# A gated decoder layer on eight cores: the feed-forward net as 16-bit products, passes moved between engines, and new orders

## The chip, the cores and the metric

The kernel runs on all eight NeuronCores of one Trainium2 chip. Each core has five engines with a queue of instructions each: TensorE (PE: matrix products; PEld: its weight loads), VectorE (DVE), ScalarE (ACT), GpSimd (POOL) and SyncE (SP, which only issues DMAs here). A queue is worked off in order; between engines, semaphores set the order. Each core has 4 of the 32 batches and all the weights, and no core waits for another. The metric is the device time in microseconds (us) of the slowest core.

## The reference, cut to what matters

All inputs and outputs are 32-bit floats; a batch has 128 tokens of 256 features. `_ln` is a layer norm with gain and bias, `_layernorm` one without.

```python
def _L0_xattn_ref(x, encoder_output, ...):            # 16 heads of 16, inner width 1024
    a = _mha(x, x, x, s_wq, ..., tgt_mask);            x = _ln(x + a, ln1_g, ln1_b)
    a = _mha(x, encoder_output, encoder_output, c_wq, ..., src_mask); x = _ln(x + a, ln2_g, ln2_b)
    f = relu(x @ ff_w1 + ff_b1) @ ff_w2 + ff_b2
    return _ln(x + f, ln3_g, ln3_b)
def _weight_quant(w):                                  # ternary
    scale = 1.0 / clip(mean(abs(w)), 1e-05);           return clip(round(w * scale), -1.0, 1.0) / scale
def _act_quant(x):                                     # 8 bits, a scale for each token
    scale = 127.0 / clip(max(abs(x), axis=-1, keepdims=True), 1e-05)
    return clip(round(x * scale), -128.0, 127.0) / scale
def _L0_ffn_ref(x, w_gate, w_up, w_down):              # _bitlinear: product of the two quantised
    return _bitlinear(silu(_bitlinear(x, w_gate)) * _bitlinear(x, w_up), w_down)

x = x + tanh(g_xattn[0]) * _L0_xattn_ref(_layernorm(x), ctx_1024, masks, ...)
x = x + tanh(g_ffn[0]) * _L0_ffn_ref(_layernorm(x), w_gate, w_up, w_down)
```

## The kernel before

A core works on its 4 batches as two groups (0 and 1) of two batches. A group goes through: `Ap` (norm, transposition `T`, projections `Q`, `K`, `V`), self-attention `A`, `Bp` and attention `B` to the context, the feed-forward net `C`, and the ternary net `E`. Steps of group 0 and group 1 are interleaved. Each engine has a list of steps written out by hand (`ORDER`), such as `0:C.F.1.0`: group 0, net `C`, step `F`, batch 1, half 0; `set` marks preparations that run once. `FILL` gives for some steps a number of filler products (128 x 512, L678) that TensorE runs ahead of the step's own and whose result is overwritten. Three PSUM banks `lin_A`, `lin_B`, `lin_C` serve all steps but the attention's own; `BANK` says which step uses which, and a step in a bank waits until the one before it there has been read.

**Attention.** Queries and keys are split into a high and a low 16-bit part and written into `stk` by DMAs of the SP queue (`inQ`, `inK`, L625: four for each); the upper 64 rows of each of the four `stk` are cleared once by VectorE (`set.zero`, L1092). `smax` forms the scores of four heads, and VectorE takes the row maxima (L1174). After the fourth, VectorE splits the 16 maxima of a row into two parts (L1182, L1184); step `M` transposes both on TensorE (L820) and ScalarE copies them (L1019); `scores` forms the transposed scores less the maxima in `st`. ScalarE takes the exponential twice, in 32 bits (L1012) and in 16 (L1014), and GpSimd the difference of the two, `elo` (L1408). `values` waits for the whole of `elo` and multiplies with the values, `O` transposes the result (copied by VectorE, L584), and `W` projects it.

**Feed-forward net.** For each batch `C.T` transposes the input (ScalarE copies it, L580); two steps `F` each form four 128-column blocks, each a 16-bit bias product (L711) and two 32-bit products (L701), and are evacuated with the relu by ScalarE (half 0, L580) or VectorE (half 1, L582); `F2` waits for both halves and runs eight 32-bit products of 256 columns (L701). `w1` and `w2` are loaded by SP straight into place.

**Ternary net.** The three matrices are loaded into `late`; ScalarE takes the mean of the absolute values (`abs`, L975) and scales and rounds (`scale`, L979); VectorE clips in two passes (`clip`, L1122 and L1123). For each batch: `norm` and the small steps of `quant` on VectorE, the quantisation itself on ScalarE (L1030), `TQ`, four products `GU` with tanh on ScalarE, the row maximum (`R`, `Q2`, VectorE), the second quantisation in two halves on ScalarE (L1037), two transpositions `DN.k.0` and `DN.k.1` with copies on ScalarE (L1053), and the product `DN.k.2` (L919), after which the output goes out (L1318, SP).

**Front.** GpSimd writes eight constants before the other engines start (`N_FIRST`), the last one the clearing of `brows` (L1362). VectorE splits the bias row (`set.rows`, L1096), SP sends it out to DRAM and back into `brows`, and GpSimd spreads the query and key biases (L1390), for which the first `Q` waits.

Of the kernel before, what the change touches and what calls it, by code (L numbers as in the profile page):

```python
# [28 lines left out]
P = 128  # L29
# [32 lines left out]
EVACUATES = {  # L62
    "T": "ACT", "O": "DVE", "F0": "ACT", "F1": "DVE",
}


def evacuates(step):

    if step[0] in ("Ap", "Bp") and step[1] == "T":
        return EVACUATES["T"]  # L70
    if step[1] == "O":
        return EVACUATES["O"]
    if step[0:2] == ("C", "T"):
# [19 lines left out]
    + [("set", "zero", n) for n in range(2 * NG)] + [("set", "w", n) for n in HEADS_APART] + [("set", "load", n) for n in ("x", "cx", "ln", 2, 4, 6, *range(8, 13))] + [("set", "bv", i) for i in range(2)]  # L93
# [1382 lines left out]
```

## Time and profile before

| what | value |
|---|---|
| median of 3 runs | 185.87 us (185.07 to 186.68) |
| the profiled execution | 186.81 us |
| its span, slowest core (core 3) | 185.0 us |
| spans of the eight cores | 179.9 to 185.0 us |
| TensorE busy, of the span | 156.4 us (85%) |
| VectorE | 125.7 us (68%) |
| ScalarE | 83.3 us (45%) |
| GpSimd | 61.0 us (33%) |

The profile is taken on the slowest core of one execution. Busy times are averages over stretches with different limits; what an edit is worth depends on which wait ends last where it stands. TensorE overlaps products, so the distance from start to start says more than the length of one. TensorE's clock is granted by the chip, and a stretch can run below full speed (1.00).

### The profile page before, as it was taken

The numbers are of one execution on the slowest core, as the hardware profiler recorded it, in microseconds if no ns is written. First come the engines' busy times: TensorE is split into PE (matmuls) and PEld (weight loads), VectorE is DVE, ScalarE is ACT, GpSimd is POOL, SyncE is SP. The second block draws the span as 40 slices with busy tenths as digits, with TensorE's granted clock in tenths as the row PEclk, the third lists the DMA queues.
The fourth block names the chain that finished last, engine by engine and source line by source line (L and its number), as shares of the span: only waits on it lengthen the run. The fifth ranks groups of instructions, "written<-read, shape, count | busy, mean of one in ns | idle before, by whom it ended". The sixth has DMA issues, their size and how long they took to land.

```text
span 185.0 us, 3700 instructions; the slowest of 8 cores (179.9 to 185.0 us)
## 1 busy us (share of the span) xinstructions
PE 156.4 (85%) x1435; PEld 118.3 (64%) x1435; DVE 125.7 (68%) x322; ACT 83.3 (45%) x117; POOL 61.0 (33%) x63
## 2 busy tenths in 40 slices
PE   0267999599799899699897599999999999986783
PEld 0035877368688677477765389889869778842341
DVE  0734386974375878477898952998479887789561
ACT  1413152209665439477851355423632543343561
POOL 7515600004444518743620542845341111011000
PEclk9999999969999999999999999999999999999798
DMA  5636895273249802890019200000000000100001
GB/s 132 186 79 264 127 128 202 57 113 93 76 154 164 367 9 58 250 147 5 0 47 204 94 4 2 4 0 4 0 0 4 0 0 0 34 0 22 6 0 57
DMA packets 8025, 14.29 MB, mean 77 GB/s; under 512 B 1456, under 2 KB 6214, under 8 KB 7369
## 3 DMA queue, kind: packets, MB, share of 16 engines
q1 hardware_dynamic: 7398, 13.92, 30.7%
q10 hardware_dynamic: 611, 0.15, 0.5%
q8 instruction: 11, 0.18, 0.4%
q14 instruction: 5, 0.04, 0.1%
HBM read 9.34 MB, written 0.54 MB: 53 GB/s over the span
## 4 chain that ended last, share of the span: by engine, by line
PE 60%; issue 13%; DVE 12%; ACT 8%; POOL 5%; POOLq 0%; DVEq 0%; ACTq 0%
PE lin_C L701 12%; PE lin_A L701 7%; PE lin_B L701 7%; PE smax L809 3%; PE st L841 3%; PE st L839 3%; ACT ehi L1014 2%; ACT e L1012 2%; PE smax L805 2%; PE lin_B L909 2%; PE lin_A L678 2%; PE smax L802 1%; PE lin_A L909 1%; PE st L834 1%; POOL brows L1362 1%
## 5 line engine op out<-in xcount | busy, mean ns | idle before, releaser
L1408 POOL TENSOR_TENSOR elo<-e,ehi 128x1024 f16<-128x1024 f32 x16 | 34.1, 2129 | 49.1 <-ACT ehi L1014 48.9
L1399 POOL TENSOR_TENSOR lrs<-lve,neghalf 128x1 f32<-128x1 f32 (+1 forms) x18 | 11.4, 634 | 50.6 <-DVE lve L1144 50.4
L839 PE MATMUL st<-stk_Q,stk_K 128*128 128x128 f16 x128 | 16.9, 219 | 0.5 <-ACT ehi L1014 0.5
L1174 DVE TENSOR_REDUCE nm_A<-smax 128x4 f32<-128x512 f32 x16 | 10.6, 687 | 5.4 <-PE smax L809 5.4
L809 PEld LDWEIGHTS smax<-stk_K,stk_Q 128*128 128x128 f16 x128 | 10.4, 102 | 5.1 <-issue 0.8
L1012 ACT ACTIVATE e<-st,xcol 128x1024 f32<-128x1024 f32 x8 | 8.9, 1114 | 10.0 <-PE st L841 10.0
L839 PEld LDWEIGHTS st<-stk_Q,stk_K 128*128 128x128 f16 x128 | 12.5, 98 | 1.2 <-ACT ehi L1014 0.6
L809 PE MATMUL smax<-stk_K,stk_Q 128*128 128x128 f16 x128 | 13.1, 228 | 0.0
L1174 DVE TENSOR_REDUCE nm_B<-smax 128x4 f32<-128x512 f32 x16 | 10.4, 682 | 3.8 <-PE smax L809 3.7
L1012 ACT ACTIVATE e<-st 128x1024 f32<-128x1024 f32 x8 | 8.2, 1025 | 9.2 <-PE st L841 9.2
L678 PE MATMUL lin_B<-identb 128*128 128x512 bf16 x21 | 6.5, 403 | 5.9 <-POOL brows L1362 5.1
L857 PE MATMUL av<-vhi_all,ehi 128*128 128x17 f16 x128 | 11.1, 171 | 0.0
L860 PE MATMUL av<-vhi_all,elo 128*128 128x17 f16 x128 | 11.1, 170 | 0.0
L857 PEld LDWEIGHTS av<-vhi_all,ehi 128*128 128x128 f16 x128 | 10.3, 96 | 0.5
L860 PEld LDWEIGHTS av<-vhi_all,elo 128*128 128x128 f16 x128 | 10.0, 96 | 0.0
L701 PE MATMUL lin_C<-hT_C,w 128*128 128x128 f32 x64 | 9.3, 288 | 0.0
L701 PE MATMUL lin_B<-hT_C,w 128*128 128x128 f32 x64 | 9.3, 288 | 0.0
L802 PE MATMUL smax<-mask_add,ident_huge 128*128 128x512 bf16 x16 | 6.8, 426 | 2.5 <-DVE nm_A L1174 2.5
L1014 ACT ACTIVATE ehi<-st,xcol 128x1024 f16<-128x1024 f32 x8 | 8.9, 1108 | 0.0
L841 PE MATMUL st<-mT_A,head_row 128*128 128x128 bf16 x64 | 8.9, 219 | 0.0
L701 PEld LDWEIGHTS lin_B<-hT_C,w 128*128 128x128 f32 x64 | 8.4, 192 | 0.2
L701 PEld LDWEIGHTS lin_C<-hT_C,w 128*128 128x128 f32 x64 | 8.4, 192 | 0.2
(277 smaller groups left out, 435.0 us busy)
## 6 DMA issues: line engine op xcount, KB each, us to landing
w<-in_ff_w SPq DMA_DIRECT2D x2, 1024.0 KB, 6.7
late<-in_pairs SPq DMA_DIRECT2D x2, 512.0 KB, 5.7
stk_Q<-qk_AQ SPq DMA_DIRECT2D x8, 128.0 KB, 3.7
stk_K<-qk_AK SPq DMA_DIRECT2D x8, 128.0 KB, 4.4
late<-in_w_gate SPq DMA_DIRECT2D x1, 1024.0 KB, 6.4
stk_K<-qk_BK SPq DMA_DIRECT2D x8, 128.0 KB, 4.6
late<-in_w_up SPq DMA_DIRECT2D x1, 1024.0 KB, 6.6
late<-in_w_down SPq DMA_DIRECT2D x1, 1024.0 KB, 9.8
```

Source lines behind the costliest of these rows:

```text
L678: eng.matmul(bank, identb[:, :], identb[:, :].unsqueeze(1).to_broadcast([P, 4, P]), start=True, stop=True)
L701: mm = eng.matmul(dst, lhs(k), rhs(k), start=(start and k == 0), stop=(end and k == n_k - 1))
L809: mm = eng.matmul(bank[:, i * P:(i + 1) * P], stk[g, "Q"][:, h, tok], stk[g, "K"][:, h, tok], start=False, stop=True, skip_group_check=True)
L839: eng.matmul(dst, stk[st_.g, "K"][:, h, tok], stk[st_.g, "Q"][:, h, tok], start=(s == "B"), stop=False, skip_group_check=True)
L841: mm = eng.matmul(dst, head_row[:, h, :], mT[s][:, b, :], start=False, stop=True, skip_group_check=True)
L857: eng.matmul(dst, high_e, vhi[s][st_.g][:, b, h, :], start=True, stop=False, skip_group_check=True)
L860: mm = eng.matmul(dst, low_e, vhi[s][st_.g][:, b, h, :], start=False, stop=True, skip_group_check=True)
L1012: eng.activation(e32[:, (n - 1) % 2, :], st[:, :], ACT.Exp, scale=SCORE, bias=mask)
L1014: eng.activation(ehi[:, (n - 1) % NE, :], st[:, :], ACT.Exp, scale=SCORE, bias=mask).then_inc(st_drained, 1)
L1174: eng.tensor_reduce(nm[s][:, b, 4 * part:4 * part + 4], smax[(turn - 1) % 2][:, :].rearrange("p (h k) -> p h k", h=4), AX_X, ALU.max, nega ...
L1399: eng.tensor_tensor(lrs[n][:, a:b], lve[n][:, a:b], neghalf[:, 0:b - a], ALU.pow).then_inc(ln_rstd[n], 1)
L1408: eng.tensor_tensor(elo[:, (k - 1) % NE, :], e32[:, (k - 1) % 2, :], ehi[:, (k - 1) % NE, :], ALU.subtract).then_inc(elo_ready, 1)
```

## The change

- `C.T` and `F` are evacuated as two 16-bit parts, the high one by ScalarE, the low one by VectorE; `w1` and `w2` are loaded into `late`, and split by ScalarE and VectorE (`set.w.8`, `set.w.9`). Each product of `C` becomes three 16-bit ones (`three`). `F2` starts on the first half.
- The four clearings of `stk` become copies of zeros by ScalarE; the last pass of each clip goes to ScalarE, the first to one pass on VectorE; all copies of `O` go to ScalarE; the first quantisation and half 1 of the second go to VectorE.
- The maxima are transposed once in 32 bits and split afterwards (ScalarE high, VectorE low). `elo` is formed in four parts, and `values` waits for each.
- `DN.k.2` starts after the first of its two transposed halves. The clearing of `brows` is no longer among the constants that everything waits for, and runs over half as many elements.
- `BANK`, `ORDER` and `FILL` are new throughout (59 filler products for 73). `C.T` of group 0 waits for the last clip on ScalarE.

```diff
-    "T": "ACT", "O": "DVE", "F0": "ACT", "F1": "DVE",
+EPARTS = 4
+EVACUATES = {"T": "ACT", "O": "ACT"}
 ORDER = {
     "PE": """
-        0:Ap.T 0:Ap.Q 0:Ap.K 0:set.bv.0 0:Ap.V 0:Bp.V 1:Ap.T 0:Bp.K 1:Ap.K 1:Ap.Q 0:A.smax.0.0
+        0:Ap.T 0:Ap.Q 0:Ap.K 0:Ap.V 0:set.bv.0 1:Ap.T 1:Ap.Q 1:Ap.K 0:set.bv.1 0:A.smax.0.0 0:A.smax.0.1
...
     "ACT": """
-        0:set.w.1 0:set.w.0 0:Ap.T 0:set.w.4 0:Ap.Q 0:set.bv.0 0:Ap.K 0:Ap.V 0:set.w.5 1:Ap.T 0:set.bv.1
+        0:set.zero.0 0:set.zero.1 0:Ap.T 0:set.w.0 0:set.bv.0 0:set.zero.2 0:set.w.1 0:Ap.Q 0:Ap.V
+        0:set.gate 0:Ap.K 1:Ap.T 0:set.zero.3 0:set.bv.1 0:set.w.5 1:Ap.Q 1:Ap.K 0:A.M.0 0:A.scores.0.0
...
     "SP": """
-        0:set.load.x 0:set.rows 0:set.load.4 0:set.load.2 0:set.load.6 0:Ap.inQ 0:Ap.inK 0:set.load.10
+        0:set.rows 0:set.load.2 0:set.load.x 0:set.load.4 0:set.load.6 0:Ap.inQ 0:Ap.inK 0:set.load.8
+        1:Ap.inQ 1:Ap.inK 0:set.load.ln 0:set.load.cx 0:set.bv.0 0:set.bv.1 0:set.load.10 0:set.load.9
+        0:Bp.inK 0:Bp.inQ 0:set.load.11 0:set.load.12 1:Bp.inK 1:Bp.inQ 0:E.DN.0.2 0:E.DN.1.2 1:E.DN.0.2
...
+                    if n in (11, 12):
+                        eng.wait_ge(u_hi[n - 3], 1)
+                        eng.wait_ge(u_lo[n - 3], 1)
+            def three(dst, lhs, rhs, n_k, end=True):
+                for k in range(n_k):
+                    for n, (a, b) in enumerate(((0, 0), (0, 1), (1, 0))):
+                        mm = eng.matmul(dst, lhs(a, k), rhs(b, k), start=False, stop=(end and k == n_k - 1 and n == 2))
+                return mm
...
-                        mm = products(dst, lambda c: w1[:, c, f * P:(f + 1) * P],
-                                      lambda c: hT["C"][:, c, b * P:(b + 1) * P], DC, start=False)
+                        mm = three(dst, lambda q, c: w1[q][:, c, f * P:(f + 1) * P],
+                                   lambda q, c: hT["C"][q][:, c, b * P:(b + 1) * P], DC)
...
-                eng.wait_ge(max_ready[s], G * st_.g + b + 1)
-                eng.transpose(bank[:, :].bitcast(BF16)[:, 0:P], nm2[s][:, b, :], identb[:, :]).then_inc(fill, 1)
+                eng.wait_ge(smax_drained, count("smax", st_.g, (s, "smax", b, 3)))
+                eng.transpose(bank[0:NH, 0:P], nm[s][:, b, :], ident[:, :]).then_inc(fill, 1)
...
-                eng.wait_ge(elo_ready, n)
                 for i in range(8):
+                    if i % (8 // EPARTS) == 0:
+                        eng.wait_ge(elo_ready, (n - 1) * EPARTS + i // (8 // EPARTS) + 1)
...
+                elif what == "zero":
+                    eng.activation(stk[n // 2, "QK"[n % 2]][QROWS:P, :, :].rearrange("p h n -> p (h n)").bitcast(F32).rearrange(
+                        "p (r c) -> p r c", c=QROWS), ident[QROWS:P, 0:QROWS].unsqueeze(1).to_broadcast(
+                        [P - QROWS, NH * T // (2 * QROWS), QROWS]), ACT.Copy).then_inc(u_zero, 1)
...
+                elif what == "clip":
+                    eng.wait_ge(u_clip, n + 1)
+                    eng.activation(ternary[n], raw[10 + n], ACT.Copy, bias=-MAGIC).then_inc(u_ternary, 1)
...
+                elif name == "F":
+                    hi, lo = four_of(st_.step)
+                    eng.wait_ge(high[s], st_.high_value(st_.step))
+                    eng.scalar_tensor_tensor(lo, bank[:, :], 0.0, hi, ALU.max, ALU.subtract).then_inc(drain, 1)
...
+                elif what == "M":
+                    eng.wait_ge(max_hi[s], G * g + b + 1)
+                    eng.tensor_tensor(mT[s][LO:MROWS, b, :], bank[0:NH, 0:P], mT[s][0:NH, b, :],
+                                      ALU.subtract).then_inc(drain, 1)
...
+                    eng.tensor_scalar(q1m[:, k, :], h4[:, k, :], c1[:, k:k + 1], MAGIC, ALU.mult, ALU.add).then_inc(q_ready, 1)
...
+                    eng.tensor_scalar(q2m[:, 512:1024], z2[:, 512:1024], s2[:, 0:1], MAGIC, ALU.mult, ALU.add).then_inc(q2_ready[1], 1)
```

## Rows read from the trace of the kernel before

**Rows 1.** Busy time by stretch: PE, PEld, DVE, ACT, POOL; then clock granted, DMA share, GB/s.

```profile
0.00:35.00 35.00, 23.28 (x98) 16.47 (x98) 18.06 (x40) 10.18 (x19) 12.45 (x27) 1.00 0.63 148
35.00:66.00 31.00, 27.81 (x313) 21.54 (x314) 19.79 (x51) 15.34 (x20) 11.72 (x7) 0.94 0.60 154
66.00:106.00 40.00, 34.45 (x405) 25.30 (x403) 31.47 (x67) 23.49 (x26) 18.16 (x12) 1.00 0.40 93
106.00:163.00 57.00, 56.26 (x547) 47.60 (x548) 42.77 (x128) 24.82 (x37) 17.51 (x16) 1.00 0.01 4
163.00:185.00 22.00, 14.58 (x76) 7.40 (x73) 13.58 (x40) 9.44 (x15) 1.14 (x2) 0.90 0.05 18
```

**Rows 2.** Spans of two cores, with the mean clock granted.

```profile
core 2: 179.9 us, clock 1.000
...
core 3: 185.0 us, clock 0.979
```

**Rows 3.** Busy time by stretch of the filler products (L678) alone.

```profile
35.00:66.00 31.00, 1.99 (x5) 0.55 (x6) 0.94 0.60 154
66.00:106.00 40.00, 10.48 (x38) 3.26 (x38) 1.00 0.40 93
```

**Rows 4.** Timeline of the front: start us, us, engine, line, operation.

```profile
5.10 0.41 DVE L1096 TENSOR_SCALAR e<-e 22x128 f16<-22x128 f32 x1 [5.10 <-POOL brows L1362]
...
15.02 0.40 PE L709 MATMUL lin_C<-level,brows_qk 128*128 128x256 f16 x1 [2.18 <-POOL brows_qk L1390]
...
33.10 0.38 PE L802 MATMUL smax<-mask_add,ident_huge 128*128 128x512 bf16 x1
...
33.49 1.76 DVE L1092 MEMSET stk_K<- 64x2048 f32 x1 [0.38 <-issue]
...
35.29 0.69 DVE L1174 TENSOR_REDUCE nm_A<-smax 128x4 f32<-128x512 f32 x1
```

**Rows 5.** Chain that ended last: a step F, an F2, a ternary last product.

```profile
138.61 0.50 PE lin_B L701 x4
139.17 0.50 PE lin_B L701 x4
...
145.72 3.47 PE lin_C L701 x16
...
157.53 0.87 PE lin_C L919 x8
```

**Rows 6.** Timeline: two attention score products in turn, 128 columns each.

```profile
111.54 0.22 PE L839 MATMUL st<-stk_Q,stk_K 128*128 128x128 f16 x1
...
111.60 0.22 PE L841 MATMUL st<-mT_B,head_row 128*128 128x128 bf16 x1
```

**Rows 7.** Groups by line and engine: busy us, mean ns of one.

```profile
L839 PEld LDWEIGHTS st<-stk_Q,stk_K 128*128 128x128 f16 x128 | 12.5, 98 | 1.2 <-ACT ehi L1014 0.6
...
L1122 DVE TENSOR_SCALAR late<-late 128x2048 f32<-128x2048 f32 x3 | 5.4, 1799 | 0.0
...
L1160 DVE SCALAR_TENSOR_TENSOR qk_AK<-lin_B,qk_AK 128x512 f16<-128x512 f32 x2 | 1.4, 682 | 0.0
...
L584 DVE COPY oT_B<-lin_A 128x256 f32<-128x256 f32 x2 | 0.8, 425 | 1.2 <-PE lin_A L871 1.1
...
L975 ACT ACTIVATE wgT<-late 128x2048 bf16<-128x2048 f32 x1 | 1.9, 1912 | 0.0
...
L580 ACT ACTIVATE hT_C<-lin_A 128x256 f32<-128x256 f32 x4 | 1.5, 384 | 6.3 <-PE lin_A L737 6.3
...
L1399 POOL TENSOR_TENSOR lrs<-lve,neghalf 128x1 f32<-128x1 f32 (+1 forms) x18 | 11.4, 634 | 50.6 <-DVE lve L1144 50.4
```

**Rows 8.** Timeline: an operation of VectorE and a difference on GpSimd start together.

```profile
103.56 2.41 DVE L1221 SCALAR_TENSOR_TENSOR h<-res_B,lrs,ln_all 128x256 f32<-128x256 f32 x1
103.56 2.13 POOL L1408 TENSOR_TENSOR elo<-e,ehi 128x1024 f16<-128x1024 f32 x1
```

**Rows 9.** Timeline of the tail: both halves of Q2 on ScalarE.

```profile
178.31 1.52 ACT L1037 ACTIVATE late<-late,magic_col,s 128x512 f32<-128x512 f32 x2 [0.24 <-DVE s L1311]
```

More of the change, by code:

```diff
@@ L223, in high_lane @@
         return "high_" + step[0][0]
+    if step[0:2] in (("C", "T"), ("C", "F")):
+        return "high_C"
     return None
@@ L273 @@
     + [("POOL", [(s, n, b) for b in range(G)]) for s, n in (("C", "stats"), ("E", "norm"))]
-    + [("ACT", [("E", "quant", b) for b in range(G)])]
 )
@@ L710, in bias @@
                 if tokens:
-                    eng.matmul(dst, brows[:, col:col + P], level[:, 0:tokens], start=True, stop=False)
+                    eng.matmul(dst, brows[:, col:col + P], one16[:, :], start=True, stop=False)
                 else:
-                    eng.matmul(dst, level[:, 0:P], brows[:, col:col + width], start=True, stop=False)
+                    ones_ = eight16 if name == "ff_b2" else level
+                    eng.matmul(dst, ones_[:, 0:P], brows[:, col:col + width], start=True, stop=False)
             def tokens(st_, s, name):
@@ L896, in beside @@
                 if kind == "F2":
[L897 to L898 removed]
+                    eng.wait_ge(*st_.read(("C", "F", k, 0)))
                     if st_.g == 0:
[L900 removed]
+                        eng.wait_ge(u_const, N_CONST)
+                        eng.wait_ge(u_lo[9], 1)
                     bias(bank[:, 0:D], "ff_b2", 0, D, 0)
[L902 to L903 removed]
+                    three(bank[:, 0:D], lambda q, c: fT[q][:, k, c, :], lambda q, c: w2[q][:, c, :], FC // 2, end=False)
+                    eng.wait_ge(*st_.read(("C", "F", k, 1)))
+                    mm = three(bank[:, 0:D], lambda q, c: fT[q][:, k, FC // 2 + c, :], lambda q, c: w2[q][:, FC // 2 + c, :],
+                               FC // 2)
                 if kind == "GU":
@@ L1097, in prepare @@
                     eng.scalar_tensor_tensor(blo, bq, WS, bhi, ALU.mult, ALU.subtract).then_inc(u_split, 1)
+                elif what == "w" and n >= 8:
+                    hi, lo = (part[:, :, :].rearrange("p c n -> p (c n)") for part in (w1, w2)[n - 8])
+                    eng.wait_ge(u_hi[n], 1)
+                    eng.scalar_tensor_tensor(lo, raw[n], WS, hi, ALU.mult, ALU.subtract).then_inc(u_lo[n], 1)
                 elif what == "w":
@@ L1311, in quantised @@
                     eng.tensor_scalar(s2[:, :], r2[:, :], kap[:, k:k + 1], QMAX, ALU.mult, ALU.mult).then_inc(scale2, 1)
+                    eng.wait_ge(scale2, v)
+                    wait(eng, *(st_.full(("E", "DN", k - 1, 1)) if k else st_.full(("E", "DN", G - 1, 1), back=1)))
+                    eng.tensor_scalar(q2m[:, 512:1024], z2[:, 512:1024], s2[:, 0:1], MAGIC, ALU.mult, ALU.add).then_inc(q2_ready[1], 1)
                     eng.tensor_scalar(od[:, k:k + 1], t2[:, :], kd[:, 0:1], None, ALU.mult).then_inc(small2, 1)
@@ L1339, in _ @@
                     feed(st_, *st_.step[1:])
-                elif lane_of(st_.step) and name not in ("M", "scores"):
+                elif lane_of(st_.step) and name != "scores":
                     prep(st_, what[0], name)
```

290 lines of the change are left out of this document (145 added, 145 removed).

## The prediction

> **What bounds the kernel now.** I read first the busy time of each engine by stretch [rows 1], with borders where the work changes kind: the front up to the first attention maxima (0 to 35 us), self-attention of group 0 (35 to 66), the mixed attention (66 to 106), the last attention beside the feed-forward net (106 to 163) and the tail, in which only the ternary net of group 1 is left (163 to 185). TensorE is busy 56.26 of 57 us from 106 to 163: there it is the bound, and work taken from it shortens the stretch. Before that it is not: from 66 to 106 it is busy 34.45 of 40 us, but 10.48 of those are filler products [rows 3] that stand where it would otherwise wait. So about 16 of those 40 us are waits, on chains that pass through VectorE (31.47 of 40 us) and ScalarE (23.49). In the tail every engine waits for the next.
>
> Then the cores [rows 2]: core 2, at full clock throughout, takes 179.9 us, core 3 185.0. Core 3 was granted 0.94 of the clock from 35 to 66 and 0.90 in the tail [rows 1]. The time is that of the slowest core: the profiled execution took 186.81 us, 1.8 more than the span of core 3. The median of the runs shown is 185.87, 0.9 below it.
>
> Last the timeline of the front [rows 4]: VectorE starts at 5.10 us, released by the clearing of `brows`; TensorE waits 2.18 us for the spread query biases at 15.02; the first maxima product runs at 33.10, and the first maximum is taken only at 35.29, since VectorE is still clearing `stk` (1.76 us from 33.49).
>
> **Feed-forward net as 16-bit products.** One 32-bit block of a step `F` (bias and two products, each recorded as two instructions) comes every 139.17 - 138.61 = 0.56 us; the 16 instructions of `F2` take 3.47 us [rows 5]. There are 8 steps `F` of four blocks and 4 steps `F2`. After the change a block is seven 128-column 16-bit products, and `F2` has 24 of 256 columns. The attention scores are such products, each with a fresh stationary matrix: they come 0.055 us apart [rows 6]. The last product of the ternary net has 256 columns: 0.87 us for 8, 0.109 each [rows 5]. So a block falls from 0.56 to 7 x 0.055 = 0.39 and `F2` from 3.47 to 24 x 0.109 = 2.62: 32 x 0.17 + 4 x 0.85 = 8.8 us off TensorE, all of it in the stretch that TensorE bounds.
>
> The weight loads of these products are 98 ns long in the records [rows 7] and lie under the products before them. The Trainium skill, page TensorE: Matmul & The Clock Gate, section Back-to-back issue gap, says that a stream of weight load and 128-column matmul sustains about 81 ns per pair. By that a block would cost 7 x 81 = 567 ns, and the steps `F` would gain nothing. The rows of this kernel's own scores are nearer to the case, and I go by them.
>
> What it costs: every output of `C.T` and `F` is now split, high part on ScalarE, then low part on VectorE, which reads the high part. VectorE gets 8 low parts of `F` at 0.68 (a split of the same shape [rows 7]) and loses 4 evacuations as long: +2.7. It gets 4 of `C.T` at 0.425 (a PSUM operation on 256 columns [rows 7]): +1.7. The quantisation of 256 columns moves to it (3 in this stretch, under 0.43 each, as SBUF is not dearer than PSUM in these rows): +1.3. Half of `Q2` moves too, 2 x 0.68 at most: +1.4. The four copies `O` go to ScalarE: -1.7. Together +5.4, to 48.2 us. TensorE has 56.3 - 8.8 = 47.5 left, before filler: the new list has 12 filler products up to the last `F2` where the old one has 4, each of 512 columns, so four times 0.055: +1.8. The two engines are then level, and neither can be busy all the time. Bounds for the stretch: -8.8 if VectorE follows; 0 if it does no better than the 85% that 48.2 of 57 us is. I take -3.5, for VectorE at 90% (48.2/0.90 = 53.5).
>
> **The front.** Off VectorE go four clearings of 1.76, 7.1 us. They become copies on ScalarE of 2048 columns, 1.91 each by the pass over as many columns [rows 7]: 7.6 us on an engine busy 10.18 of 35. TensorE does two steps fewer before the first maxima (`Bp.V` and `Bp.K` of group 0: 16 instructions of 3.47/16 = 0.22 and two biases, some 3.7 us) and one more (`bv.1`, 0.9). The clearing of `brows` moves behind VectorE's start, so the bias row leaves up to 2.5 us earlier; that is worth at most the 2.18 us for which TensorE waits. The SP queue sends the first bias row ahead of the second half of `x` and of a weight pair; those wait for its two transfers. The second half of `x` is needed at the second norm, whose step also moves behind `Q`. In front of `K`'s high part ScalarE now does `V` and the gates: some 1.1 us, and SP's key transfers wait behind it. The first maximum can move from 35.29 to about 29.5, where the keys land: -5.9 at best. The 3.7 us of moved products come back between 35 and 66, where TensorE has 31 - 27.81 + 1.99 = 5.2 us of waits and filler to take them. If nothing absorbs them, 5.9 - 3.7 leaves -2.2; if the keys land late as well, 0. I take -3.5.
>
> **35 to 106.** VectorE loses 3 of the 6 passes of the clips (5.4 if as long as the pass that stays [rows 7]), the splitting of the maxima before their transposition, and 4 copies `O` (1.7); it gets two low parts of 2048 columns for the weights. Those are not shown; 0.68 for 512 columns gives 2.7 each as the upper bound, and I take 2.3. It gets also one low part for each of the 8 transposed maxima. Splitting after transposition adds a hop: TensorE, ScalarE, VectorE, TensorE. The step behind it is the scores, and the lists put another maxima product between. Behind the wait for the high part in VectorE's queue stand the next reductions of 0.68. ScalarE gets 3 clips, 2 high parts (1.91 each) and 4 copies `O` (0.38 [rows 7]): 11 us over 71 us, in which it was busy 38.8. All stand in the same queue as the exponentials, and each can hold one up. The loads of the two weight matrices move forward in the SP queue; those of `w_up` and `w_down` wait for the low parts. The transfers of the second group's keys are behind that wait, but their own data is later.
>
> The differences in four parts: a whole one takes 2.13 us, so a part at least 0.53. A GpSimd operation on one column takes 0.63 [rows 7], so at most 0.53 + 0.63 = 1.16; near the lower end, as the 0.63 is a power. The values can start 1.5 us earlier and end some 0.3 later. They mostly have other work ahead of them: 0. Something else is worth more: a VectorE operation on 256 columns took 2.41 us when it started together with such a difference [rows 8], as long as that and a little more; behind a part it could lose about a quarter of that. For the whole part I take -2.0; bounds -5 (VectorE's relief in series) and +13 (below).
>
> **Tail by halves.** At 178.31 both halves of `Q2` run on ScalarE in 1.52 us [rows 9]; then they run side by side, and the last product starts on the first half. Off the path: half of that, less the wait for the copies in series, 0.6; and 0.4 for the quantisation without ScalarE. -1.0, bounds 0 and -2.
>
> **Sum.** -3.5 - 2.0 - 3.5 - 1.0 = -10.0: 176.8 against the profiled 186.81, 175.9 against the median. I predict 176.0.
>
> **Rivals.**
> A: VectorE becomes the bound from 106 to 163 and stays at 85%. For it: 48.2 us of work beside 47.5 of TensorE. Against it: its queue has stretches without a gap. The stretch gains 0.3 in place of 3.5: 179.2.
> B: the weight loads are not hidden; each of the seven products of a block takes its 98 ns: 32 x (7 x 0.098 - 0.56) = +4.0, `F2` -3.4, so +0.6 in place of -3.5: 180.1. The 0.055 us of the scores speaks against it. The section of the Trainium skill's page TensorE: Matmul & The Clock Gate quoted above points this way.
> C, slower: ScalarE from 35 to 106. Its new 2048-column passes and copies, with one clearing beside the first attention, come to 3 x 1.91 + 2 x 1.91 + 4 x 0.38 + 1.9 = 13 us. If all stand in series before exponentials: 176.0 + 13 = 189. It decides once more than 12 of the 13 us are exposed. Against it: 32 us without work there, filler around it.
> D, no change: the front gives nothing (keys late), VectorE bounds the late stretch, and a quarter of C's passes are exposed: 0 - 2.0 + 3.3 - 0.3 - 1.0 = 0: 185.9.
> E, better: TensorE's waits become short enough that the clock of no core falls. On core 3 that would give back 0.06 x 31 + 0.10 x 22 = 4.1 us [rows 1]; core 2 shows that it can be so. Against it: eight cores must all escape, and the list leaves new waits. 171.9.
>
> **Chances.** Forecast 0.47, A 0.23, B 0.04, C 0.09, D 0.09, E 0.08. I call it no change within 1% (184.0 to 187.7), about what a measurement of this kernel can tell. Faster: 0.47 + 0.23 + 0.04 + 0.08 = 0.82; same 0.09 (D); slower 0.09 (C). The range 169.5 to 183 leaves out C and D: below it reaches past E by the front's other 2.4 us, above past B by some 3 us of exposed ScalarE work.
>
> **What the new profile would show.** The products of `F` 0.055 us apart and a block near 0.39; `F2` near 2.6. The first maximum near 29.5 to 31 us, with no clearing on VectorE before it. From the first `C.T` to the last `F2`: TensorE below 95%, VectorE above 85%. VectorE operations of 2.4 us beside a difference gone. Step by step the forecast falls if TensorE's wait moves to the low parts (A), blocks take 0.6 or more (B), or the exponentials start behind clips while their scores are ready (C).

## The result, and the profile after

The changed kernel takes 174.68 us in the median (174.33 to 175.54), the kernel before 185.66 beside it: ratio 0.9426, 95% interval 0.9377 to 0.9475. That is 11.0 us less, where 10.0 were forecast. Ratios here and below leave out executions in which the cores of a die ran at a lower clock and took some per cent longer; for zeros_dve two of five are left. The profiled execution took 175.54 us, 1.8 more than the span of its slowest core.

Spans of two cores of the changed kernel, the slowest and the one with the full clock; before, the pair was 185.0 and 179.9 [rows 2]:

```profile
core 0: 173.7 us, clock 0.990
...
core 5: 171.2 us, clock 1.000
```

So the core at full clock gained 8.7 us, and the slowest stands 2.5 us above it in place of 5.1. To see where the 8.7 lie I compare the two full-clock cores (2 before, 5 after) at the same work: the first maximum, the first mixed exponential, the residual of the last `F2`. Instructions by line (durations in ns min/median/max, then first and last start in us), core 2 before:

```profile
L1174 DVE TENSOR_REDUCE nm_A<-smax x16: 680/686/694, 32.2 to 64.8; 128x4 f32<-128x512 f32 x16
...
L1012 ACT ACTIVATE e<-st,xcol x8: 1107/1113/1117, 81.0 to 127.3; 128x1024 f32<-128x1024 f32 x8
...
L1231 DVE TENSOR_TENSOR late<-lin_A,h x2: 424/424/425, 131.0 to 158.1; 128x256 f32<-128x256 f32 x2
```

and core 5 of the changed kernel:

```profile
L1216 DVE TENSOR_REDUCE nm_A<-smax x16: 678/689/692, 29.7 to 64.9; 128x4 f32<-128x512 f32 x16
...
L1050 ACT ACTIVATE e<-st,xcol x8: 1107/1114/1118, 76.6 to 120.5; 128x1024 f32<-128x1024 f32 x8
...
L1268 DVE SCALAR_TENSOR_TENSOR late<-lin_C,h x2: 417/422/426, 122.7 to 146.2; 128x256 f32<-128x256 f32 x2
```

| up to | before | after | gained in this stretch |
|---|---|---|---|
| first maximum | 32.2 | 29.7 | 2.5 |
| first mixed exponential | 81.0 | 76.6 | 1.9 |
| residual of the last F2 | 158.1 | 146.2 | 7.5 |
| end | 179.9 | 171.2 | -3.2 |

The last two belong together: the new order puts the last `F2` ahead of two ternary products (`0:E.GU.1.3`, `1:E.GU.0.0`), a transposition and the first down product of group 0, which then come behind it. From the first mixed exponential on, 4.3 us are gained.

Busy time by stretch on the slowest core (columns as in [rows 1]), where 31, 60 and 105 us stand near the work of 35, 66 and 106 (the first maximum, the transposition ahead of the mixed queries, the first `C.T`), and the late part is cut at 128 and 150. Work has crossed the last border: 13 of the 16 exponentials start before 105 us, where 11 started before 106.

```profile
0.00:31.00 31.00, 17.52 (x74) 12.80 (x74) 12.38 (x35) 16.34 (x22) 11.60 (x29) 0.94 0.72 174
31.00:60.00 29.00, 27.95 (x325) 21.76 (x322) 20.11 (x43) 17.19 (x23) 12.30 (x18) 1.00 0.72 157
60.00:105.00 45.00, 39.41 (x494) 29.44 (x494) 31.28 (x73) 37.19 (x39) 26.01 (x39) 1.00 0.39 83
105.00:149.00 44.00, 41.30 (x530) 34.54 (x533) 37.47 (x115) 17.87 (x31) 15.39 (x25) 1.00 0.01 2
...
106.00:128.00 22.00, 21.79 (x313) 18.89 (x313) 17.25 (x53) 11.26 (x17) 12.22 (x21) 1.00 0.01 3
128.00:150.00 22.00, 19.41 (x219) 15.59 (x218) 20.71 (x68) 6.16 (x12) 2.55 (x6) 1.00 0.00 1
150.00:168.00 18.00, 13.30 (x76) 6.79 (x74) 16.71 (x46) 7.71 (x13) 1.13 (x2) 1.00 0.05 16
```

From the first `C.T` to the last `F2` (105 to 149 us) TensorE is busy 94% and VectorE 85%, where the prediction had below 95 and above 85. The two are not full at the same time. Up to 128 us TensorE is (21.79 of 22), as it was before from 106 to 163. Behind that VectorE is (20.71 of 22, 16.71 of 18), and TensorE's 19.41 hold 2.38 of filler. VectorE's timeline from 127.6 us on names one short wait and then the one for the last product; all between is work in series:

```profile
127.58 0.69 DVE L1328 SCALAR_TENSOR_TENSOR late<-tanhg,lin_A 128x512 f32<-128x512 f32 x1
...
164.78 0.69 DVE L1328 SCALAR_TENSOR_TENSOR late<-tanhg,lin_A 128x512 f32<-128x512 f32 x1 [0.26 <-ACT tanhg L1083]
...
171.07 0.48 DVE L1361 SCALAR_TENSOR_TENSOR late<-lin_B,od,x 128x256 f32<-128x256 f32 x1 [2.37 <-PE lin_B L941]
```

The chain of work that ended last (on core 0, the slowest) shows the new products, and a transfer of 9.19 us, where the chain of the kernel before passed none:

```profile
72.11 9.19 DMA late<-in_w_down
...
106.86 0.34 PE lin_A L715 x6
...
110.84 2.62 PE lin_A L715 x24
```

A block of `F` comes every 0.39 us (107.25 - 106.86 in the next row of that view) and `F2` takes 2.62, against 0.56 and 3.47 [rows 5]. The transfer is that of the down-weights. The second feed-forward matrix used to stay in its place; now it is split, and the down-weights take its place, once VectorE has made the low part.

Timeline of ScalarE around the one exponential of the mixed attention up to 106 us that is late, its scores having ended at 82.64:

```profile
81.32 1.91 ACT L1005 ACTIVATE wdT<-late 128x2048 bf16<-128x2048 f32 x1 [1.27 <-DMA late<-in_w_down]
...
83.23 2.08 ACT L1012 ACTIVATE late<-late,magic_col,sw 128x2048 f32<-128x2048 f32 x1
85.22 1.10 ACT L1050 ACTIVATE e<-st,xcol 128x1024 f32<-128x1024 f32 x1
```

It waits 2.58 us, behind a pass that waits for that transfer and one more; both are passes that the kernel before had too. The other thirteen of the exponentials before 107 us start within 1.0 us of their scores, eleven of them within 0.4.

The wait for the transfer differs from core to core. Timeline of ScalarE on core 5, where the same pass starts without one:

```profile
78.85 1.92 ACT L1005 ACTIVATE wdT<-late 128x2048 bf16<-128x2048 f32 x1
```

From the first to the last mixed exponential, the five cores without this wait (1, 2, 3, 5 and 7) take 43.9 to 44.0 us; cores 4, 6 and 0, whose waits are 0.19, 0.59 and 1.27 us, take 44.3, 44.7 and 45.3. So the transfer costs the slowest core 1.4 us and most cores nothing.

Timeline of the front, TensorE and VectorE:

```profile
14.31 1.03 PE L707 MATMUL lin_C<-hT_A,w_AK 128*128 128x256 f32 x4
...
16.95 0.38 DVE L1135 COPY w_BK<-late 128x256 f32<-128x256 f32 x1 [8.74 <-DMA late<-in_pairs]
...
25.35 1.91 PE L707 MATMUL lin_B<-hT_A,w_AQ 128*128 128x256 f32 x4
...
30.78 3.49 DVE L1216 TENSOR_REDUCE nm_A<-smax 128x4 f32<-128x512 f32 x5 [1.06 <-PE smax L826]
```

There is no clearing on VectorE any more, and the first maximum comes at 30.78 us in place of 35.29 [rows 4]. But VectorE now waits 8.74 us for a weight pair, and four products that take 1.03 us at 14.31 take 1.91 at 25.35: core 0 was granted 0.50 of the clock from 24 to 26 us, and from 0 to 35 us seven of the eight cores have 0.95, core 5 has 1.00. This differs between executions: in the profile of the same kernel run again (after_again) three cores have 0.95 and five 1.00.

### The profile page after: what moved, and what is told of

Same layout as the page of the kernel before. It is cut to its first block, busy times and chain, and to the rows that moved or that the text cites. A ratio compares the mean times of both kernels' runs of the same rounds, so it can differ in the third digit from the quotient of the medians.

```text
span 173.7 us, 3930 instructions; the slowest of 8 cores (170.8 to 173.7 us)
## 1 busy us (share of the span) xinstructions
PE 142.7 (82%) x1512; PEld 107.5 (62%) x1517; DVE 120.0 (69%) x317; ACT 98.3 (57%) x130; POOL 66.4 (38%) x113
## 2 busy tenths in 40 slices
DMA packets 8026, 14.31 MB, mean 82 GB/s; under 512 B 1456, under 2 KB 6214, under 8 KB 7369
## 4 chain that ended last, share of the span: by engine, by line
PE 34%; DVE 18%; issue 15%; ACT 14%; DMA 13%; POOL 3%; SPq 1%; DVEq 0%; POOLq 0%; ACTq 0%
DMA late<-in_w_down 5%; DMA late<-in_pairs 4%; PE lin_B L707 4%; PE lin_A L707 3%; ACT ehi L1052 3%; PE st L856 2%; ACT late L1012 2%; PE st L858 2%; ACT e L1050 2%; PE lin_C L715 2%; PE lin_A L715 2%; DMA brow<-e 2%; PE lin_C L707 2%; POOL lrs L1444 2%; PE lin_B L715 2%
## 5 line engine op out<-in xcount | busy, mean ns | idle before, releaser
L1455 POOL TENSOR_TENSOR elo<-e,ehi 128x256 f16<-128x256 f32 x64 | 41.8, 685 | 39.3 <-ACT ehi L1052 39.3
L1444 POOL TENSOR_TENSOR lrs<-lve,neghalf 128x1 f32<-128x1 f32 (+1 forms) x18 | 10.9, 607 | 42.6 <-DVE lve L1178 42.5
L826 PEld LDWEIGHTS smax<-stk_K,stk_Q 128*128 128x128 f16 x128 | 9.8, 98 | 4.8
L826 PE MATMUL smax<-stk_K,stk_Q 128*128 128x128 f16 x128 | 12.3, 219 | 0.0
L760 PE MATMUL lin_C<-ident,h 128*128 128x128 f32 x16 | 3.0, 317 | 9.7 <-DVE h L1374 8.4
L707 PE MATMUL lin_B<-hT_A,w_AQ 128*128 128x256 f32 x16 | 7.1, 591 | 2.2 <-ACT w_AQ L986 1.4
L760 PEld LDWEIGHTS lin_C<-ident,h 128*128 128x128 f32 x16 | 2.0, 160 | 10.1 <-issue 8.3
L1052 ACT ACTIVATE ehi<-st 128x1024 f16<-128x1024 f32 x8 | 8.2, 1021 | 0.0
L858 PE MATMUL st<-mT_B,head_row 128*128 128x128 bf16 x64 | 8.0, 219 | 0.0
L858 PEld LDWEIGHTS st<-mT_A,head_row 128*128 128x128 bf16 x64 | 6.3, 98 | 1.9
```

What stands on the lines that cost most here:

```text
L707: mm = eng.matmul(dst, lhs(k), rhs(k), start=(start and k == 0), stop=(end and k == n_k - 1))
L826: mm = eng.matmul(bank[:, i * P:(i + 1) * P], stk[g, "Q"][:, h, tok], stk[g, "K"][:, h, tok], start=False, stop=True, skip_group_check=True)
L858: mm = eng.matmul(dst, head_row[:, h, :], mT[s][:, b, :], start=False, stop=True, skip_group_check=True)
L1052: eng.activation(ehi[:, (n - 1) % NE, :], st[:, :], ACT.Exp, scale=SCORE, bias=mask).then_inc(st_drained, 1)
L1444: eng.tensor_tensor(lrs[n][:, a:b], lve[n][:, a:b], neghalf[:, 0:b - a], ALU.pow).then_inc(ln_rstd[n], 1)
L1455: eng.tensor_tensor(elo[:, (k - 1) % NE, at], e32[:, (k - 1) % 2, at], ehi[:, (k - 1) % NE, at], ALU.subtract).then_inc(elo_ready, 1)
```

## Experiments

Theory: TensorE's relief pays in the late stretch until VectorE is level with it; the front pays through VectorE; and what TensorE waits for costs more than the wait, since the granted clock falls behind it. Rivals: TensorE alone sets the late stretch; ScalarE's new passes (C) or the new transfer hold the attention up; each wait costs itself and no more. Every run stands beside runs of the kernel before on its chip, whose medians were 185.8 to 186.6 us. The changed kernel had the ratio 0.9426 and, run again, 0.9412; I compare with 0.942 and take 186 us for 1.

| run | ratio (interval) | us against the changed kernel |
|---|---|---|
| after_again | 0.9412 (0.9357 to 0.9467) | 0 |
| ff_two | 0.9346 (0.9262 to 0.9430) | -1.4 |
| ff_nolo | 0.9175 (0.9095 to 0.9254) | -4.6 |
| ff_four | 0.9768 (0.9688 to 0.9847) | +6.5 |
| quant_act | 0.9601 (0.9503 to 0.9700) | +3.4 |
| zeros_dve | 0.9731 (0.9673 to 0.9790) | +5.8 |
| w5_late | 0.9439 (0.9367 to 0.9512) | +0.4 |
| whole_elo | 0.9535 (0.9484 to 0.9586) | +2.1 |
| clips_dve | 0.9681 (0.9638 to 0.9723) | +4.9 |
| w9_early | 0.9703 (0.9652 to 0.9753) | +5.3 |
| front_keys | 0.9445 (0.9395 to 0.9495) | +0.5 |
| front_fill | 0.9382 (0.9343 to 0.9421) | -0.7 |

> The changed kernel itself, for the comparison with the runs beside it on one chip: a ratio of 0.9426 to the kernel before, within 0.005.

**The late stretch: ff_four, ff_two, ff_nolo.**

```diff
-enumerate(((0, 0), (0, 1), (1, 0)))
+enumerate(((0, 0), (0, 1), (1, 0), (1, 1)))      # ff_four
+enumerate(((0, 0), (0, 1)))                      # ff_two
+enumerate(((0, 0), low))                         # ff_nolo: low is the weights' part
-eng.scalar_tensor_tensor(lo, bank[:, :], 0.0, hi, ALU.max, ALU.subtract)
+eng.memset(lo[0:1, 0:1], 0.0)                    # ff_nolo, C.T alike
```

> The changed kernel with the fourth product (low times low) added in the feed-forward net: TensorE gets 7.0 us more, about what the 16-bit products took from it (8.8), with splits and orders unchanged. By the rate of the prediction (3.5 us gained for 8.8 saved): +2.8, 177.5. Theory V: +2 to +4, 177 to 179, as only the part before 127 us is TensorE's. Rival P, one for one: +7.0, 181.7.

> The changed kernel with two in place of three 16-bit products per chunk of the feed-forward net (the product with the low part on the stationary side is left out, so the output lacks it). TensorE loses 8 steps F x 4 blocks x 2 x 0.055 us = 3.5 and 4 F2 x 8 x 0.109 = 3.5, together 7.0 us; VectorE and all orders stay. Theory V (from about 127 us on VectorE has no gap, so TensorE's time counts only before that, where half of these products lie): 174.7 - 2.5 = 172.2, range 171 to 174. Rival P (TensorE still sets the pace of the late stretch, and the gain came one for one from it): 174.7 - 7.0 = 167.7.

> As the run with two products, but the product left out is the one with the low part of the activations, and VectorE's low parts of C.T (4) and F (8) shrink to one element each (the output lacks that product). TensorE loses the same 7.0 us; VectorE loses 8 x 0.6 + 4 x 0.34 = 6.2 us by their distance in the timeline, less 12 operations of 0.06. Theory V: some 3 to 4 us below the run with two products, near 168.5. Rival P: the same as that run, within 1 us.

Windows of the late stretch, ff_four:

```profile
106.00:128.00 22.00, 22.00 (x315) 20.27 (x313) 14.67 (x44) 10.30 (x15) 9.72 (x17) 1.00 0.01 3
128.00:150.00 22.00, 19.85 (x253) 15.72 (x251) 19.10 (x59) 5.56 (x11) 4.74 (x9) 1.00 0.01 1
```

and ff_two:

```profile
106.00:128.00 22.00, 20.09 (x297) 16.87 (x295) 18.05 (x55) 11.15 (x17) 12.47 (x21) 1.00 0.01 2
128.00:150.00 22.00, 17.15 (x147) 11.09 (x145) 20.77 (x68) 7.06 (x13) 2.83 (x5) 1.00 0.01 1
```

7.0 us more of products cost 6.5 (5.0 to 7.9): nearly one for one, as P had it, and theory V's +2 to +4 is too low. The rate of the prediction (3.5 for 8.8) is no measure here, as its 3.5 was net of 5.4 us of new work on VectorE, which ff_four leaves as it is. 7.0 us less gain only 1.4, which its interval doesn't tell from nothing, nearer to V (-2.5) than to P (-7.0): TensorE falls to 20.09 and 17.15 of 22 us while VectorE has 18.05 and 20.77. With VectorE's low parts gone too, another 3.2 us go, as V had it. So the change brought the two engines level: a load on TensorE is paid nearly in full, a relief of TensorE alone hardly pays, a relief of both does.

**The tail: quant_act.**

```diff
-eng.tensor_scalar(q1m[:, k, :], ..., MAGIC, ALU.mult, ALU.add)       # VectorE
+eng.activation(q1m[:, k, :], ..., ACT.Identity, scale=c1, bias=magic_col)
-eng.tensor_scalar(q2m[:, 512:1024], ..., MAGIC, ALU.mult, ALU.add)   # VectorE
+eng.activation(q2m[:, 512:1024], ..., ACT.Identity, scale=s2, bias=magic_col)
```

> The changed kernel with the quantisation of 256 columns and the second half of Q2 back on ScalarE, as in the kernel before. VectorE loses 4 x 0.27 + 4 x 0.40 = 2.7 us by their distance in the timeline, nearly all of it after 127 us; the second half runs behind the first on ScalarE again. Theory V: the relief outweighs the longer step, -1.0, 173.7 (172.5 to 174.5). The prediction's tail step (halves side by side 0.6, quantisation without the hop 0.4, gained): +1.0, 175.7.

It is slower by 3.4 us (1.5 to 5.2): theory V, by which the relief of VectorE outweighs the longer step, falls. VectorE has 2.7 us less to do and gaps in their place. The slowest core (4) and one with full clock (2), 128 to 150 us:

```profile
core 4 of [0, 1, 2, 3, 4, 5, 6, 7], span 176.5 us
128.00:150.00 22.00, 17.75 (x180) 13.78 (x179) 16.96 (x53) 6.96 (x13) 2.28 (x4) 0.92 0.00 1
```

```profile
core 2 of [0, 1, 2, 3, 4, 5, 6, 7], span 172.6 us
128.00:150.00 22.00, 18.27 (x173) 13.82 (x176) 18.30 (x60) 8.23 (x16) 2.83 (x5) 1.00 0.00 1
```

Core 2 is the earliest of four cores at full clock (172.6 to 175.1 us), and the cores differ from the front on. From the first mixed exponential to the end the four take 97.0 to 97.7 us, core 5 of the changed kernel 94.6: the hop to ScalarE costs 2.4 to 3.1 us at full clock. Core 4, whose clock was 0.92 in this stretch, takes 98.7, so that the lost clock adds 1.0 to 1.7 there.

**The front: zeros_dve.**

```diff
-ACT: 0:set.zero.0 0:set.zero.1 ... 0:set.zero.2 ... 0:set.zero.3
+DVE: 0:Ap.N 0:set.zero.0 ... 0:set.mask 0:set.zero.1 ... 0:set.zero.2 0:set.zero.3 0:A.smax.0.0
```

> The changed kernel with the four clearings of stk back on VectorE as memsets (1.76 us each), at the places they had in the kernel before: one behind the first norm, one behind the mask, two right ahead of the first maximum. The prediction's front step (-3.5 us, of which VectorE's relief is the main part): +3.5, ratio 0.961. Theory H (VectorE idles 8.74 us for a weight pair and 3.13 for the second queries, so two clearings are hidden, and two in front of the first maximum move it from 30.8 to about 33.2): +1.5, ratio 0.950. Rival: all four hidden, 0.9426 +- 0.003.

It costs 5.8 us, more than the theories gave. On core 7 VectorE clears until 34.04, the next maxima product waits 3.71 us for its reduction, and then the clock is at half. Timeline and windows of that core:

```profile
32.28 1.76 DVE L1124 MEMSET stk_K<- 64x2048 f32 x1 [0.38 <-issue]
...
34.83 0.61 PE L821 MATMUL smax<-mask_add,ident_huge 128*128 128x512 bf16 x1 [3.71 <-DVE nm_A L1217]
```

```profile
32.00:34.00 2.00, 0.00 (x0) 0.00 (x0) 1.72 (x1) 0.00 (x0) 0.00 (x0) 0.96 1.10 122
34.00:36.00 2.00, 1.18 (x6) 0.71 (x7) 1.44 (x4) 0.00 (x0) 0.00 (x0) 0.50 0.89 90
36.00:38.00 2.00, 2.00 (x12) 1.15 (x11) 1.56 (x3) 0.00 (x1) 0.00 (x0) 0.50 0.01 1
38.00:40.00 2.00, 2.00 (x13) 1.27 (x12) 1.94 (x5) 0.27 (x1) 0.00 (x0) 0.50 0.05 12
```

From 34 to 40 us it is granted 0.50, which is 1.2 GHz. All eight cores of this run lost clock from 35 to 66 us (0.91 to 0.97); none of the changed kernel did. The first maximum is 3.3 us later than in the changed kernel (34.08 for 30.78), and from it to the first exponential core 7 takes 7.3 us in place of 5.4. Theory H was right on the place, low on the shift (2.4) and left out the clock.

**ScalarE and the transfer: clips_dve, w9_early.**

```diff
-eng.activation(ternary[n], raw[10 + n], ACT.Copy, bias=-MAGIC)            # clips_dve
+eng.tensor_scalar(ternary[n], raw[10 + n], MAGIC, None, ALU.subtract)    # on VectorE
-SP: 0:Bp.inQ 0:set.load.11 0:set.load.12                                 # w9_early
+SP: 0:set.load.11 0:set.load.12 0:Bp.inQ    ACT: 0:set.w.9 0:A.O.1    DVE: 0:A.N.1 0:set.w.9
```

> The changed kernel with the last pass of the three clips (to 16 bits) back on VectorE, right behind its first pass. ScalarE loses 3 x 1.91 = 5.7 us between 71 and 101 us, where it is busy without a gap for long; VectorE gets 3 x 1.8 = 5.4. Rival C of the prediction (ScalarE's passes hold up exponentials): clearly faster, by up to the 2.6 us for which one exponential waits with its scores ready (85.22 us), ratio 0.930. Theory N (the exponentials start within 0.6 us of their scores but for two, so ScalarE's passes lie beside the path, while VectorE's reductions now wait behind 3 us at a time): 0 to +1.5, ratio 0.942 to 0.950.

It is 4.9 us slower. Taking 5.7 us from ScalarE gains nothing; with the exponentials' timeline above, C falls. The loss has two parts. From the first maximum to the end, five cores of this run take 143.9 us; the five of the changed kernel that don't wait for the down-weights take 141.5 or 141.6. These 2.4 us are the price of the move itself, above theory N's 1.5. The other three cores (3, 5 and 7) take 147.0 to 147.7. The slowest (3) shows what they wait for: VectorE, SP, ScalarE, TensorE.

```profile
69.56 1.23 DVE L1156 TENSOR_SCALAR wgT<-late 128x2048 bf16<-128x2048 f32 x1
71.33 2.28 DVE L1130 SCALAR_TENSOR_TENSOR w<-late,w 128x2048 f16<-128x2048 f32 x1
...
73.69 0.33 SPq L602 DMA_DIRECT2D late<-in_w_down  x1
...
83.91 1.91 ACT L1006 ACTIVATE wdT<-late 128x2048 bf16<-128x2048 f32 x1 [2.53 <-DMA late<-in_w_down]
...
86.06 0.56 PE L701 MATMUL lin_C<-rs,ones 128*128 128x1 f32 x2 [2.10 <-ACT wdT L1006]
```

The window of that core from 86 to 88 us:

```profile
86.00:88.00 2.00, 1.94 (x29) 1.42 (x30) 1.24 (x6) 2.00 (x2) 0.00 (x0) 0.50 0.00 0
```

The pass that VectorE got back stands ahead of the low part of the second matrix. The down-weights leave 1.6 us later than at 72.11 and take 10.2 us; ScalarE waits 2.53 us for them in place of 1.27, TensorE 2.10 for ScalarE, and then the clock is at 0.50. So on these three cores the new transfer is on the path, though no clip is. That the later start makes the wait is not shown: on core 1 they leave at 74.20, take 7.2 us, and nothing waits. The transfer takes 6.8 to 7.2 us on the five cores without a wait and 9.2 to 10.2 on the three with one; why it is longer there stays open.

> The changed kernel with the split of the second feed-forward matrix moved forward: ScalarE's high part (63.5 us) in front of the second copy O of group 0, VectorE's low part (69.8 us) behind the second N of group 0, and the transfers of the up- and down-weights ahead of the second mixed queries in the SP queue. The down-weights take the place of that matrix in memory and leave only behind its low part (72.1 us); they take 9.19 us on the chain. Theory T (this new wait is on the path): they leave near 67 us, the exponential that waits at 85.22 starts up to 2.6 us earlier, end -1.5, ratio 0.933. Rival: the wait only fills time that the order of the attention leaves anyway, ratio 0.942 +- 0.003.

This was meant to bring that transfer forward, and doesn't show what it would be worth: the matrix itself lands only at 56.4 us, ScalarE waits 4.43 for it with the attention's copy behind, TensorE 3.48, and the clock falls again. All eight cores wait for it, 2.24 to 5.24 us. Timeline of its core 1, and its window from 58 to 60 us:

```profile
56.37 1.91 ACT L984 ACTIVATE w<-late 128x2048 f16<-128x2048 f32 x1 [4.43 <-DMA late<-in_ff_w]
...
58.69 0.37 PE L730 MATMUL lin_C<-brows,level 128*128 128x256 f16 x1 [3.48 <-ACT oT_A L581]
```

```profile
58.00:60.00 2.00, 1.31 (x4) 1.15 (x5) 0.00 (x0) 2.00 (x4) 0.00 (x0) 0.50 0.11 37
```

On core 3 of the same run TensorE waits nearly as long, and the clock stays at 1.00. Timeline, then its window from 58 to 60 us:

```profile
57.85 0.27 PE L730 MATMUL lin_C<-brows,level 128*128 128x256 f16 x1 [3.41 <-ACT oT_A L581]
```

```profile
58.00:60.00 2.00, 2.00 (x11) 1.77 (x11) 0.90 (x4) 2.00 (x3) 0.00 (x0) 1.00 0.06 25
```

From the first maximum to the first mixed exponential core 3 takes 51.6 us and core 1 53.0, where core 5 of the changed kernel takes 46.9. So 4.7 us are the wait for the matrix without any loss of clock, and the lost clock adds 1.4. Behind that point no core loses to the down-weights any more: all eight take 43.9 or 44.0 us from the first to the last mixed exponential.

**The pieces of the differences: whole_elo.**

```diff
-EPARTS = 4
+EPARTS = 1
```

> The changed kernel with each difference in one piece of 1024 columns (2.13 us) in place of four of 256 (0.685 each, 2.56 together as the pieces overlap). The prediction's step (the values 1.5 us earlier but hidden: 0; VectorE operations of 2.4 us beside a difference gone: up to 2.0): +0 to +2.0, ratio 0.943 to 0.953. Theory L (the values wait on the chain now that TensorE has fewer fillers, and a tail end of 1.5 us shows in several of the 16): +2.5, ratio 0.956. Rival S (shorter in sum, so the four pieces cost GpSimd 0.43 each time): -0.5, ratio 0.940.

2.1 us slower (1.2 to 3.1), just above the top of the prediction's span and below theory L. The long VectorE operations of [rows 8] are back. Timeline of core 4, VectorE and GpSimd:

```profile
92.85 2.13 POOL L1455 TENSOR_TENSOR elo<-e,ehi 128x1024 f16<-128x1024 f32 x1 [4.65 <-ACT ehi L1052]
...
92.98 2.01 DVE L1178 TENSOR_TENSOR lve<-lmv,eps_col 128x1 f32<-128x1 f32 x1
```

This operation on one column, whose median is 0.16 us, ends with the difference (94.99 and 94.98). On each of the eight cores three of the 18 of its kind are long (2.0, 1.2 and 1.05 us on core 4), and all of these end within 0.02 us of the end of a difference. On core 4 the three take 4.3 us together, where 0.5 would be usual. In the changed kernel the longest of that kind is 0.50 us on every core. The four pieces, longer in sum (the group shows 0.685 each), also let the values start earlier. How much of the 2.1 us each of the two makes was not isolated.

**Waits in the front: w5_late, front_keys, front_fill.**

```diff
-DVE: 0:Ap.N 0:set.w.5 0:Ap.Q ... 0:Ap.K 0:set.mask
+DVE: 0:Ap.N 0:Ap.Q ... 0:Ap.K 0:set.w.5 0:set.mask                            # w5_late, front_fill
-ACT: 0:Ap.Q 0:Ap.V 0:set.gate 0:Ap.K
+ACT: 0:Ap.Q 0:Ap.K 0:Ap.V 0:set.gate                                          # front_keys
+DVE: 0:Ap.Q 0:Ap.K 1:Ap.norm 1:Ap.N 0:Ap.V 0:set.w.5    PE: 0:set.bv.0 0:Ap.V   # front_keys
+FILL: 0:Ap.Q=3 0:set.bv.0=5 1:Ap.Q=3                                          # front_fill
```

> The changed kernel with one step moved on VectorE: the spreading of the second pair's key weights (w.5), which waits 8.74 us for its transfer ahead of the low part of the queries, goes behind the low part of the keys. Theory W: the wait is on the path, queries' low part at about 15.2 in place of 17.25 us, first maximum near 28.8 in place of 30.8, end -2.0, ratio 0.932. Rival: the key transfers or the attention's own chain take it back, ratio 0.9426 +- 0.003.

> The changed kernel with four steps reordered in the front: the key's high part on ScalarE ahead of the value's, its low part on VectorE right behind the query's, w.5 behind the value's, and on TensorE the first bias row ahead of the values (it fills the 1.56 us in which they wait for the query's low part). Theory G (TensorE's waits of 1.56 and 1.34 us in the front cost twice: themselves and the clock, which is granted at half from 24 to 27.3 us on seven of eight cores behind them): the key's low part near 17 in place of 21.45 us, first maximum near 28.5 us, clock 1.00 in the front on most cores, end -2.0, ratio 0.931. Rival (the second group's normalisation is later behind the key's low part, and takes the place of the wait): ratio 0.942 +- 0.003.

> The kernel of the run w5_late (ratio 0.9439) with eleven filler products (128x512, 16 bits, result overwritten) on TensorE in the front: 3 ahead of the first queries, 5 ahead of the first bias row, 3 ahead of the second group's queries, into waits of 1.43, 1.22 and 0.78 us that its trace shows there. In that trace two of eight cores were granted half the clock behind these waits (0.50 from 24 to 26 us), and one of them was the slowest, 172.9 us against 169.3 on a core without the loss. Theory G (what a wait of TensorE costs beside itself is the clock behind it): the clock of 0 to 35 us is 1.00 on all cores, the first maximum near 27.5 to 28.5 us on all, the time 1.5 to 2.5 below w5_late, ratio 0.931 to 0.936. Rival (fillers delay the work behind them, or the loss only moves to a later wait): ratio 0.942 to 0.947.

The 8.74-us wait was no loss: without it VectorE waits 7.92 us for the queries' high part.

```profile
16.20 0.69 DVE L1203 SCALAR_TENSOR_TENSOR qk_AQ<-lin_B,qk_AQ 128x512 f16<-128x512 f32 x1 [7.92 <-ACT qk_AQ L1036]
```

In front_keys the keys' low part comes at 20.19 us and the second normalisation behind it at 20.80, as its rival had it. front_fill is below w5_late by 1.1 us, half of what theory G gave; the intervals of the two overlap, and its own reaches 0.9421, so that it beats the changed kernel is not shown. The clock from 0 to 35 us is 1.00 on seven cores; w5_late had 1.00 on six, the changed kernel on one in its first profile and on five in after_again, so that the filler holds the clock is not shown. The eighth, the slowest, stands for 2.21 us for which the profile names no releaser, and its clock falls there (timeline, then the window from 28 to 32 us):

```profile
29.49 0.59 PE L821 MATMUL smax<-mask_add,ident_huge 128*128 128x512 bf16 x1 [2.21 <-issue]
```

```profile
28.00:32.00 4.00, 2.51 (x14) 1.52 (x15) 1.30 (x2) 0.60 (x1) 0.00 (x0) 0.62 0.90 236
```

## Why the prediction came out, step by step

The time (176.0 against 174.68) and the price of the products held. That the sum came so near is in part luck: on full-clock cores the front gave 1.0 us less than forecast, the slowest core's distance from them gave 2.6 us for which no term stood, and the two late steps came out right together (4.3 us for 4.5) with a load that was not the one assumed. In the prediction's own order:

- **Products of F and F2**: 0.39 and 2.62 us, as worked out from the scores. B falls: the seven products of a block come 0.056 us apart. The Trainium skill (TensorE: Matmul & The Clock Gate, section Back-to-back issue gap) gives about 81 ns for a pair of weight load and product; the 56 ns measured here decide.
- **106 to 163, -3.5**: the step that failed is "I take -3.5, for VectorE at 90%". From 105 to 149 us VectorE is busy 85%, the figure of A. No single rate describes the stretch: up to 128 us TensorE sets it and VectorE has 17.25 of 22, behind that VectorE runs at 94 and 93%. A was right on the 85% and that VectorE becomes the bound for the last 40 us; its price, a stretch shorter by only 0.3, does not follow, since the new order, which I did not price, moved work out of the stretch at both ends. So the -3.5 was not measured by itself; together with the tail, 4.3 us were gained from the first mixed exponential to the end, for 4.5.
- **35 to 106, -2.0**: measured 1.9 from the first maximum to the first mixed exponential, which is only a part of it. The stretched VectorE operations are there with whole differences and gone with pieces, as I had counted on. The values were priced 0; whether they start earlier to any effect is open. For the down-weights I named the wait for the low part and let it cost nothing; it costs the slowest core 1.4 us. C had 0.09: its passes stand beside the path.
- **Front, -3.5**: 2.5 on full-clock cores, 4.5 on the slowest (35.29 to 30.78). The first maximum lies within the 29.5 to 31 forecast (from 35.29 to 29.5 is 5.8 us, not 5.9; no term hangs on it). What was missing is that VectorE's lateness is paid a second time through the clock: undoing this part alone costs 5.8, of which the first maximum is 3.3 later.
- **Tail, -1.0**: undoing it costs 3.4, of which 2.4 to 3.1 at full clock. Right in sign, too small.
- **E, 0.08**: came true in part, and not as priced. Before, core 3 was 3.1 us behind core 2 at the first maximum (35.3 against 32.2), both at full clock until then; only 0.7 more came up to the first mixed exponential and 1.3 in the tail, where its clock fell: 2.0 us, where E had 4.1. Now core 0 is 1.1 us behind core 5 at the first maximum, where its clock fell, and 1.4 more behind the down-weights. My sum had nothing for either distance.
- **D** needed a front that gives nothing and 3.3 us of exposed passes; neither was there.

Open: what the new orders are worth by themselves, as no run has the old parts in the new order or the other way round. Undoing five parts singly (the products by ff_four, the clearings, the clips, the quantisation, the pieces) costs 22.7 us in sum, twice the whole gain, as each is put back into an order made for the others; so these prices can't be held against the terms of the forecast one by one. Open too is how much of the 2.1 us of whole_elo lies in the values' start. Of the versions tried that compute all of the reference, front_fill is the fastest (0.9382), by less than the intervals can tell.

## What to carry to other kernels

Where two engines are level, work added to one was paid nearly in full here (6.5 of 7.0 us) and work taken from it alone hardly (1.4 of 7.0): compare the loads of both, stretch by stretch, and ask what a new order moves across the borders. Price a wait of TensorE by itself and by the clock that may fall behind it, and do so for the slowest core. Compare cores at the same work before a difference is put down to the clock. When a tensor is given another's place in memory, its transfer hangs on the last reader: put that reader into the chain before pricing it at nothing.

## What the runs showed of the hardware that I had not expected

In three runs the granted clock stood at 0.50 (1.2 of 2.4 GHz) behind a wait of TensorE: after 3.71 us in zeros_dve, 3.48 in w9_early, 2.10 in clips_dve, for 6 to 7 us each. It is not so on every core: core 3 of w9_early waited 3.41 us and kept 1.00. In zeros_dve the clock of core 7 is back at 1.00 from 42 us on, TensorE having been busy without a gap from 36. The Trainium skill (TensorE: Matmul & The Clock Gate, section Part 1: The HAM clock gate) says that the default state is the throttled one and that activity releases it. The return in zeros_dve agrees. For timing a change it means that equal waits can measure unequally: in w9_early 4.7 us without the loss of clock and 6.1 with it.

VectorE's operation on one column took 2.01 us in place of 0.16 while a whole difference ran on GpSimd, and ended with it.
